# A four-layer graph network on one core: TensorE reports once per step, and four more moves

## The chip, the cores and the metric

The kernel runs on one core of one Trainium2 chip. The metric is the device time of one execution in microseconds (us). The figure for the kernel before is the median of three runs. A profiled execution of it gives the rows below; its times are counted from the start of its span.

## What is computed

Four message-passing layers over 3125 nodes of 64 values and 53125 directed edges, which come sorted by target (`dst`). Each layer normalizes the nodes' values, clamps them at zero, and adds its result to x:

```python
h = jnp.maximum(_layernorm(x, axis=-1), 0.0)
# 1: mean of weighted neighbours
msg = feat[src] * weight[:, None]
neigh_sum = jax.ops.segment_sum(msg, dst, num_segments=n)
rst = feat @ W_self.T + b_self + (neigh_sum / jnp.maximum(deg, 1.0)[:, None] @ W_neigh.T + b_neigh)
# 2: attention with a softmax for each channel over the edges of a target
d = gelu(layer_norm(gelu(layer_norm(x @ Wd1 + bd1)) @ Wd2 + bd2))   # x: 3 values of an edge
logits = w1[target] - w2[source] + d
e = jnp.exp(logits - seg_max[target])
out = jax.ops.segment_sum(e / denom[target] * (w3[source] + d), target, num_segments=m)
# 3: an MLP of [x[row], edge_attr] with batch norm, mean over a target's edges, a second MLP
# 4: plain sum
out = jax.ops.segment_sum(x[src], dst, num_segments=n)
```

## The kernel before

The code numbers the layers 0 to 3 (L0 to L3 in names); the text says layers 1 to 4. The edges are split into two halves, one on each 64 partitions, and walked in NCH = 52 chunks of CH = 512 edges per half. A chunk's source rows come in one of two ways. A *gathered* chunk is fetched by GpSimd with indirect DMAs (`gather_chunk`, L719); TensorE turns it (`l0_in`, L912) so that edges lie along the free dimension. A *multiplied* chunk is made by TensorE: onehot tiles (`make_onehots` on VectorE, `l0_onehot` on ScalarE) are multiplied with the node table, seven tiles u for each half hf (`l0_multiply`, L930; `multiply`, L1106), and the right rows are taken out of four quarters (`l0_first_quarter` on ScalarE, `pick` on VectorE). `MULTIPLIED` (L62) lists these chunks of each layer, `FETCHED` the others.

The sum over a target's edges is a scan along the chunk that starts anew where the target changes (`l0_scan`, L1839; L2270 in layer 4). TensorE turns the scan's result back (`l0_out`, L923), ScalarE copies it out of PSUM (`evacuate`, L1244), SP stores it. At the end of a layer GpSimd fetches the last row of each node (`last_rows`, L758), in groups of blocks of 128 nodes (GROUPS), each of which waits until enough chunks are stored; VectorE merges these in parts a, b and c.

Each engine runs one queue, written out by hand, and waits on semaphores. An instruction that ends a piece of work increments one; this is a *tell*. `past`, `n_scanned` and their like turn a chunk's number into the count to wait for.

**Layer 1** has 52 steps. A step of TensorE: input transposes of chunk c (L920), in steps 2 to 26 a count of the edges of one node block (`l0_count`, L870), the out transposes of chunk c-1 (L927), one unit of the MLP on the edges' attributes that layer 2 needs, and a part of a multiplied chunk (16 or 10 matmuls, L944). A unit u = 2i + k, in `l0_unit`, is: norm transposes of pair i-2 (L908), for even u the second linear layer of pair i-1 (`l0_mlp2`, L898), and the first linear layer of half k of pair i (`l0_mlp1`, L860). There are four units more than chunks, so four steps, `DOUBLE`, take two. VectorE's step: scan, count, pick, message of the next chunk, for odd u the normalization of pair i-1 (`norms2`, L1817 to L1834), onehots. ScalarE's step: squares for the normalization (`squares2`, L1283), evacuation, onehots, `gelu2` (L1290) and `gelu1` (L1278) of the unit, first quarters. mlp1 and the count write the same PSUM bank, which `gelu1` and VectorE's count read.

**Layer 2** has 52 chunks too. GpSimd gathers rows of 128 values for each gathered chunk; ScalarE splits a gathered chunk in two (`l1_split`, L1408); TensorE turns the first half into logits (`l1_logits`, one chunk ahead), adds the other to d (`l1_values`) and turns the two sums back (`l1_out`); VectorE makes the running maxima (`l1_max`, L2056) and sums (L2071 to L2090); ScalarE the exponentials.

**Layer 3** ends with 26 scans of two chunks each (a pair, L2216) in a loop of 13 turns, two slots in a turn; each pair is evacuated and stored, and GpSimd's `last_rows` follows. **Layer 4** works in groups of a multiplied chunk and the gathered ones behind it.

## Time and profile before

| | |
|---|---|
| Median of the runs | 1954.58 us (1954.39 to 1964.43) |
| Profiled execution | 1947.06 us |
| Its span | 1945.2 us, 22511 instructions |
| TensorE busy | 1448.4 us (74%) |
| VectorE busy | 1539.7 us (79%) |
| ScalarE busy | 939.7 us (48%) |
| GpSimd busy | 1273.0 us (65%) |
| Mean granted TensorE clock | 0.87 |
| Chain that ended last | GpSimd 32%, TensorE 24%, VectorE 22%, issue 15% |

The stages on the span's clock: layer 1 from 94 to 524 us, the tables of layer 2 to 609, layer 2 to 1046, layer 3 from 1110 (its edge pass to 1460, the scans to 1527, the nodes to 1612), layer 4 from 1612 to 1915 and its end to 1945. In rows, PE is TensorE's matmuls, PEld its weight loads, DVE VectorE, ACT ScalarE, POOL GpSimd. L and a number is a line of the kernel. The figure in brackets at the end of a timeline row is how long the engine stood idle before it, and what released it.

### The profile page before, as it was taken

How to read it: one execution, taken by the hardware profiler on the slowest of the kernel's cores; microseconds unless marked ns; L12 is line 12 of the kernel's file. 1: busy time of each engine (PE TensorE's matmuls, PEld its weight loads, DVE VectorE, ACT ScalarE, POOL GpSimd, SP SyncE). 2: the span in 40 equal slices, each digit the busy share in tenths (PEclk: the TensorE clock that was granted, in tenths of full speed). 3: DMA queues.
4: the chain of work that ended last, by engine and by line, in shares of the span. 5: the costliest groups of instructions: out<-in, count | busy, mean ns of one | idle time of the engine just before them, and what ended most of it. 6: DMA issues, size and time to landing. Idle time of an engine off the chain costs nothing.

```text
span 1945.2 us, 22511 instructions
## 1 busy us (share of the span) xinstructions
PE 1448.4 (74%) x6831; PEld 1161.8 (60%) x6831; DVE 1539.7 (79%) x2419; ACT 939.7 (48%) x1219; POOL 1273.0 (65%) x1304
## 2 busy tenths in 40 slices
PE   1088887978666776776763299999986539999992
PEld 0077776867554555554552177777765328787882
DVE  6978889767655998998996967777769668999994
ACT  1055554545248776776742144455437414444440
POOL 6877777767215777777776077777750617777776
PEclk8599998989868889888897599999995659999996
DMA  5437773433323565565555134344446413434333
GB/s 133 120 84 187 191 201 103 127 103 113 94 78 94 179 191 173 181 190 168 185 180 158 24 83 99 84 97 94 98 105 209 126 33 75 109 93 109 101 92 75
DMA packets 269791, 240.14 MB, mean 123 GB/s; under 512 B 146060, under 2 KB 215069, under 8 KB 269421
## 3 DMA queue, kind: packets, MB, share of 16 engines
q1 hardware_dynamic: 224189, 171.16, 30.5%
q0 software_dynamic: 41312, 53.83, 13.4%
q10 hardware_dynamic: 4176, 13.78, 1.9%
q8 instruction: 54, 0.88, 0.2%
q14 instruction: 60, 0.49, 0.1%
HBM read 126.46 MB, written 112.17 MB: 123 GB/s over the span
## 4 chain that ended last, share of the span: by engine, by line
POOL 32%; PE 24%; DVE 22%; issue 15%; DMA 3%; ACT 3%; DVEq 0%; POOLq 0%; ACTq 0%; SPq 0%
POOL gathered L723 30%; PE psum L1119 9%; PE psum L944 5%; DVE spare L1867 2%; PE psum L898 2%; POOL arena L775 2%; DVE scan_ring L2216 2%; DVE spare L2216 1%; DMA gathered<-table,idx 1%; PE psum L820 1%; DVE scan_ring L1851 1%; DVE rs L1828 1%; PE psum L1211 1%; PE psum L1066 1%; DMA table<-arena 1%
## 5 line engine op out<-in xcount | busy, mean ns | idle before, releaser
L723 POOL DMA_INDIRECT gathered<-table,idx x1168 | 1144.5, 980 | 541.7 <-issue 360.3
L1867 DVE COPY_PREDICATED spare<-spare,psum 64x512 f32<-64x512 uint8 x372 | 273.8, 736 | 152.0 <-ACT spare L1524 109.4
L1119 PE MATMUL psum<-rounded 128*128 128x512 f32 x1144 | 273.5, 396 | 19.8 <-DVEq L1916 19.8
L1119 PEld LDWEIGHTS psum<-rounded 128*128 128x128 f32 x1144 | 213.5, 190 | 63.5 <-DVEq L1916 20.2
L1524 ACT ACTIVATE spare<-psum 64x512 f32<-64x512 f32 x82 | 48.4, 590 | 296.0 <-PE psum L1119 295.5
L1879 DVE TENSOR_SCALAR_CACHE_REDUCE rounded<-spare,rowcol 128x1024 fp32r<-128x1024 uint16 x144 | 177.5, 1267 | 0.1
L775 POOL DMA_INDIRECT arena<-scan,rowidx x75 | 85.0, 1133 | 114.1 <-issue 83.7
L944 PE MATMUL psum<-rounded 128*128 128x512 f32 x444 | 120.7, 420 | 8.5 <-DVE spare L1867 8.5
L1119 PE MATMUL psum<-rounded_keep 128*128 128x512 f32 x456 | 122.1, 417 | 0.0
L1248 ACT ACTIVATE ostage<-psum 128x512 f32<-128x512 f32 x104 | 60.4, 596 | 113.0 <-PE psum L927 93.6
L944 PEld LDWEIGHTS psum<-rounded 128*128 128x128 f32 x444 | 86.5, 197 | 30.7 <-DVE spare L1867 12.8
L1851 DVE TENSOR_TENSOR_SCAN scan_ring<-keep,scan_ring,psum 128x512 f32<-128x512 uint8 x40 | 51.1, 1278 | 66.4 <-PE psum L920 66.1
L898 PEld LDWEIGHTS psum<-W,arena 128*128 128x128 f32 x416 | 102.1, 327 | 1.7
L1021 PE MATMUL psum<-ident,arena 128*128 128x128 f32 x416 | 73.9, 332 | 38.9 <-DVE arena L2090 38.9
L1119 PEld LDWEIGHTS psum<-rounded_keep 128*128 128x128 f32 x456 | 86.0, 192 | 25.6 <-issue 9.1
L1066 PE MATMUL psum<-rounded 128*128 128x512 f32 x364 | 98.8, 417 | 2.9 <-ACT rounded L1430 2.9
L898 PE MATMUL psum<-W,arena 128*128 128x128 f32 x416 | 100.4, 389 | 0.0
L1032 PE MATMUL psum<-ident,arena 128*128 128x128 f32 x172 | 31.8, 316 | 87.6 <-ACT arena L1414 87.6
L1021 PEld LDWEIGHTS psum<-ident,arena 128*128 128x128 f32 x416 | 63.9, 215 | 50.0 <-DVE arena L2090 49.9
L1066 PEld LDWEIGHTS psum<-rounded 128*128 128x128 f32 x364 | 69.6, 197 | 22.4 <-ACT rounded L1430 6.1
L1032 PEld LDWEIGHTS psum<-ident,arena 128*128 128x128 f32 x172 | 22.4, 160 | 99.3 <-issue 97.4
L1119 PE MATMUL psum<-rounded_spare,rounded_keep 128*128 128x512 f32 x304 | 78.5, 397 | 3.0 <-DVE rounded_spare L1879 3.0
(344 smaller groups left out, 3296.1 us busy)
## 6 DMA issues: line engine op xcount, KB each, us to landing
scan<-ostage SPq DMA_DIRECT2D x130, 256.0 KB, 2.3
scan<-arena SPq DMA_DIRECT2D x52, 512.0 KB, 4.5
gathered<-table,idx POOLq DMA_INDIRECT x1168
spare<-src_row SPq DMA_DIRECT2D x124, 128.0 KB, 5.2
d_mlp<-arena ACTq DMA_DIRECT2D x26, 512.0 KB
arena<-d_mlp SPq DMA_DIRECT2D x52, 256.0 KB, 3.0
maxima<-arena SPq DMA_DIRECT2D x52, 256.0 KB, 3.4
ea<-in_edge_attr SPq DMA_DIRECT2D x104, 128.0 KB
```

The source lines that it names most:

```text
L723: pool.indirect_dma_start(out=out[:, j, hf, :], out_offset=None, in_=tab[layer], in_offset=bass.IndirectOffsetOnAxis(ap=idx[:, j, hf * NCH ...
L775: pool.indirect_dma_start(out=into[:, b * width:(b + 1) * width], out_offset=None, in_=segs[layer], in_offset=bass.IndirectOffsetOnAxis(ap ...
L898: last = nc.tensor.matmul(P[:, 2 + k, j * 128:(j + 1) * 128], y1[k][:, j::J], W[:, WD2, :], start=False, stop=True, skip_group_check=True)
L944: last = nc.tensor.matmul(P[:, (1, 7)[t], :], parts[0][n][:, b:b + 2, :].rearrange("p b d -> p (b d)"), tile(0, m, u)[:, hf * CH:(hf + 1) ...
L1021: last = nc.tensor.transpose(P[:, 3 + n, j * 128:(j + 1) * 128], run[:, j::J], ident[:, :])
L1066: last = nc.tensor.matmul(P[:, 5 + t, :], parts[1][n][:, b:b + 2, :].rearrange("p b d -> p (b d)"), tile(1, m, u)[:, hf * CH:(hf + 1) * CH ...
L1119: last = nc.tensor.matmul(P[:, bank + t, :], parts[layer][n][:, b:b + 2, :].rearrange("p b d -> p (b d)"), tile(layer, m, u)[:, hf * CH:(h ...
L1248: nc.scalar.activation(ostage[k][:, :, :, :].rearrange("p h j d -> p j h d"), P[:, bank, :].rearrange("p (j h d) -> p j h d", h=2, d=D), A ...
L1851: v.tensor_tensor_scan(scanb[k][:, :], keep[:, at(i, k)], made, scanb[1 - k][:, CH - 1:CH], ALU.mult, ALU.add).then_inc(S("scanned", k), 1)
L1867: picked = v.copy_predicated(rows[m % 2][halves[hf], :], quarter[m % 2][halves[hf], q - 1, :], P[halves[q % 2], banks[q // 2], :])
L1879: v.tensor_scalar(tile(layer, m, u), rowb[m % 2], rowcol[:, 0, u:u + 1], None, ALU.is_equal, ALU.add, accum_out=small[:, 6, NB + u:NB + u ...
L2216: v.tensor_tensor_scan(wide[slot][:, :], keep[:, bass.ds(i * (2 * CH), 2 * CH)], arena[:, bass.ds(i * (2 * CH), 2 * CH)], wide[1 - slot][: ...
```

## The change

- *Layer 1.* TensorE no longer tells after each piece. One semaphore, "L0 steps", is told once in a step (the step's mark) on the last of its input, count and out transposes, and once more in a double step, after the first norm transposes. Scan c and count c wait for mark c; squares, gelu2, first quarters and the reuse of onehot tiles for the mark of a later step. The norm transposes go from the front of the unit to the step's end, behind the multiplies. ScalarE's order becomes squares, evacuation, first quarters, gelu2 of the step before, onehots, gelu1. DOUBLE moves.
- *Layer 2.* Logits run two chunks ahead, in two PSUM banks, with three split buffers; ScalarE splits chunk c+2 ahead of the exponential of c, and chunks 0 and 1 in the prologue. One tell per chunk. The multiplied chunks are 3, 9, ..., 51 instead of 1, 7, ..., 49.
- *Layer 3.* The last rows go to `arena` instead of `agg`, and their first wait is for one stored pair per slot instead of eight.
- *Layer 4.* 23 multiplied chunks instead of 22, in other places; one tell per group for the input transposes, one from the second chunk of a group on for the out transposes.
- *Layers 2 and 4.* The onehots' use is told twice in seven tiles.

The diff, with its repetitions left out:

```diff
+NSTEP = NCH + 1
-MULTIPLIED = {0: list(range(7, NCH, 4)), 1: list(range(1, NCH - 1, 6)), 2: [n * NCH // 19 for n in range(19)], 3: [c for c in range(NCH) if c % 12 in (0, 2, 5, 7, 9)]}
+MULTIPLIED = {0: list(range(7, NCH, 4)), 1: list(range(3, NCH, 6)), 2: [n * NCH // 19 for n in range(19)], 3: [n * (NCH - 1) // 22 for n in range(23)]}
-DOUBLE = (37, 41, 45, 49)
+DOUBLE = (37, 42, 45, 48)
+LOT = 4
...
+        l3_groups = [(c, *after(3, m)) for m, c in enumerate(MULTIPLIED[3])]
+        l3_in_of = {c: 1 + n for n, group in enumerate(g for g in l3_groups if g[1:]) for c in group[1:]}
+        l3_out_ends = [c for group in l3_groups for n, c in enumerate(group) if n >= 1 or len(group) == 1]
...
+        def l1_done(c):
+            return S("L1 steps", c % 2), c // 2 + 2
+        def stepped(c):
+            return S("L0 steps"), c + 1 + sum(d < c for d in DOUBLE)
+        def half_stepped(c):
+            return S("L0 steps"), c + 2 + sum(d < c for d in DOUBLE)
+        def step_of(unit):
+            return next(c for c in range(NCH) if unit in UNITS[c])
...
-        wsplit = [a(2 * CH) for _ in range(2)]
+        wsplit = [a(2 * CH) for _ in range(3)]
...
             for slot in range(2):
-                pool.wait_ge(S("L2 pair stored", slot), past(8, 32))
-            last_rows(2, agg, D)
+                pool.wait_ge(S("L2 pair stored", slot), past(1, 32))
+            last_rows(2, arena[:, 0:NV], D)
...
-                    pool.wait_ge(S("in transposed", g % 2), n_in_transposed(3, (g - 4) // 2 + 1))
+                    pool.wait_ge(S("L3 rows in"), l3_in_of[FETCHED[3][g - 4]])
...
-            for c in range(NCH):
+            for c in range(NSTEP):
                 if c in FETCHED[0]:
-                    l0_in(c)
+                    last = l0_in(c)
                 if COUNTED <= c < COUNTED + NB:
                     l0_count(c)
                 l0_ends(c)
                 if c:
-                    l0_out((c - 1) // 2, (c - 1) % 2)
+                    last = l0_out((c - 1) // 2, (c - 1) % 2)
+                last.then_inc(S("L0 steps"), 1)
+                if c == NCH:
+                    break
                 for u in UNITS[c]:
-                    l0_unit(u)
+                    if u % 2 == 0 and 1 <= u // 2 <= NIT:
+                        l0_mlp2(u // 2 - 1)
+                    if u < NCH:
+                        l0_mlp1(u // 2, u % 2)
                 if c == 0:
                     pe.wait_ge(*stage("h0 split"))
                 l0_multiply_after(c)
-            l0_out(NIT - 1, 1)
+                for u in UNITS[c]:
+                    if u >= 4:
+                        last = l0_norm_transpose(u // 2 - 2, u % 2)
+                        if c in DOUBLE and u == UNITS[c][0]:
+                            last.then_inc(S("L0 steps"), 1)
...
-                pe.wait_ge(S("diff made", 1 - k), past(c // 2 + k))
+                pe.wait_ge(S("diff made", k), past(c // 2))
...
-            l1_logits(0)
+            for c in range(2):
+                l1_logits(c).then_inc(S("L1 steps", c), 1)
             for c in range(NCH):
-                if c + 1 < NCH:
-                    l1_logits(c + 1)
+                if c + 2 < NCH:
+                    l1_logits(c + 2)
+                last = l1_values(c)
                 if c:
-                    l1_out((c - 1) // 2, (c - 1) % 2)
-                l1_values(c)
+                    last = l1_out((c - 1) // 2, (c - 1) % 2)
+                last.then_inc(S("L1 steps", c % 2), 1)
                 l1_multiply_after(c)
...
             def gelu1(i, k):
                 act.wait_ge(S("mlp1 made"), 2 * i + k + 1)
-                if i:
-                    act.wait_ge(S("mlp2 made"), i)
...
             def squares2(i):
-                act.wait_ge(S("mlp2 made"), i + 1)
+                act.wait_ge(*stepped(step_of(2 * i + 3)))
...
             def gelu2(i, k):
-                act.wait_ge(S("norm transposed"), 2 * i + k + 1)
+                done_in = step_of(2 * i + k + 4)
+                act.wait_ge(*(half_stepped(done_in) if done_in in DOUBLE and k else stepped(done_in + 1)))
...
-                for hf, ahead in ((0, 4), (1, 2)):
+                for hf, ahead in ((0, 3), (1, 1)):
                     if c + ahead in MULTIPLIED[0]:
                         l0_first_quarter(MULTIPLIED[0].index(c + ahead), hf)
...
-            for c in range(NCH):
-                for u in UNITS[c]:
+            for c in range(NSTEP):
+                for u in UNITS.get(c, []):
                     if u % 2 and 1 <= u // 2 <= NIT:
                         squares2(u // 2 - 1)
                 if c:
                     evacuate(0, (c - 1) // 2, (c - 1) % 2, 6)
+                l0_first_quarters_after(c)
+                if c and UNITS[c - 1][-1] >= 4:
+                    gelu2(UNITS[c - 1][-1] // 2 - 2, UNITS[c - 1][-1] % 2)
+                if c == NCH:
+                    break
                 l0_onehots_after(c)
                 for u in UNITS[c]:
-                    l0_unit(u)
-                l0_first_quarters_after(c)
-            evacuate(0, NIT - 1, 1, 6)
+                    if u < NCH:
+                        gelu1(u // 2, u % 2)
+                if c in DOUBLE:
+                    gelu2(UNITS[c][0] // 2 - 2, UNITS[c][0] % 2)
...
                     l1_split(0)
+                    l1_split(1)
...
                 l1_first_quarters(c)
+                if c + 2 in FETCHED[1]:
+                    l1_split(c + 2)
                 act.wait_ge(S("diff made", c % 2), past(c // 2 + 1))
                 num = soft[c % 2][:, CH:2 * CH]
                 nc.scalar.activation(num, num, ACT.Exp)
-                if c + 1 in FETCHED[1]:
-                    l1_split(c + 1)
...
-                    g = FETCHED[0].index(c)
-                    dve.wait_ge(S("in transposed", g % 2), n_in_transposed(0, g // 2 + 1))
+                    dve.wait_ge(*stepped(c))
                     made = P[:, 5, :]
                 dve.wait_ge(S("scanned", 1 - k), n_scanned(0, i + k))
-                dve.wait_ge(S("out transposed", k), n_out_transposed(0, i))
+                if c >= 2:
+                    dve.wait_ge(*stepped(c - 1))
...
             def l0_counted(c):
-                dve.wait_ge(S("block chosen"), b + 1)
+                dve.wait_ge(*stepped(c))
...
-                dve.wait_ge(S("in transposed", k), n_in_transposed(1, i + 1))
+                dve.wait_ge(*l1_done(c))
...
-                    dve.wait_ge(S("in transposed", g % 2), n_in_transposed(3, g // 2 + 1))
+                    dve.wait_ge(S("L3 rows in"), l3_in_of[c])
                     made = P[:, 4 + g % 2, :]
                 dve.wait_ge(S("scanned", 1 - k), n_scanned(3, i + k))
-                dve.wait_ge(S("out transposed", k), n_out_transposed(3, i))
+                if c >= 2:
+                    dve.wait_ge(S("L3 rows out"), l3_out_of[c - 2])
```

## Rows read from the trace of the kernel before

**Rows 1.** Windows by stage: window, its us, busy us per engine, clock, DMA share, GB/s
```profile
94.00:524.00 430.00, 360.80 (x1779) 307.46 (x1780) 334.36 (x686) 218.60 (x279) 290.29 (x297) 0.93 0.49 134
...
609.00:1046.00 437.00, 312.24 (x1470) 235.95 (x1470) 396.94 (x509) 295.32 (x416) 323.86 (x337) 0.88 0.58 178
...
1612.00:1915.00 303.00, 290.33 (x1410) 241.69 (x1408) 279.60 (x379) 133.43 (x174) 231.39 (x236) 1.00 0.39 98
1915.00:1945.00 30.00, 0.00 (x0) 0.00 (x0) 8.28 (x10) 0.41 (x1) 18.00 (x17) 0.50 0.27 63
```

**Rows 2.** Waits of layer 1: waiting engine and line, releaser, us, times, longest
```profile
DVE scan_ring L1851 <- PE psum L920: 66.1, 19, 7.4
```

**Rows 3.** Timeline, TensorE, layer 4: start, us, operation, count, [idle <- releaser]
```profile
1880.12 6.16 PE L1119 MATMUL psum<-rounded 128*128 128x512 f32 x26
...
1886.91 6.17 PE L1119 MATMUL psum<-rounded 128*128 128x512 f32 x26
```

**Rows 4.** Timeline, TensorE, layer 1, steps 21 to 24
```profile
255.36 0.60 PE L920 MATMUL psum<-ident,arena 128*128 128x128 f32 x4
...
256.17 0.63 PE L927 MATMUL psum<-ident,scan_ring 128*128 128x128 f32 x4
256.64 0.60 PE L908 MATMUL psum<-ident,arena 128*128 128x128 f32 x4
258.06 0.38 PE L860 MATMUL psum<-arena 88*128 88x512 bf16 x1 [0.82 <-DVE tally L1860]
...
262.84 0.66 PE L908 MATMUL psum<-ident,arena 128*128 128x128 f32 x4 [0.81 <-DVE arena L1834]
...
277.65 0.54 PE L870 MATMUL psum<-arena 125*128 125x426 bf16 x2 [1.16 <-ACT arena L1278]
```

**Rows 5.** Timeline, VectorE, layer 1, steps 21 to 25
```profile
256.00 1.28 DVE L1851 TENSOR_TENSOR_SCAN scan_ring<-keep,scan_ring,psum 128x512 f32<-128x512 uint8 x1 [2.69 <-PE psum L920]
...
272.50 0.67 DVE L1858 TENSOR_SCALAR_CACHE_REDUCE arena<-psum,tally 128x425 bf16<-128x425 f32 x1 [1.18 <-PE psum L870]
...
287.90 1.28 DVE L1851 TENSOR_TENSOR_SCAN scan_ring<-keep,scan_ring,psum 128x512 f32<-128x512 uint8 x1 [2.70 <-PE psum L920]
```

**Rows 6.** Timeline, ScalarE, layer 1, steps 22 and 23
```profile
268.38 1.02 ACT L1283 ACTIVATE arena<-psum 128x1024 f32<-128x1024 f32 x1
272.97 0.60 ACT L1248 ACTIVATE ostage<-psum 128x512 f32<-128x512 f32 x1 [3.57 <-PE psum L927]
...
276.82 0.78 ACT L1278 ACTIVATE arena<-psum,cols 128x512 f32<-128x512 f32 x1 [0.46 <-ACT arena L1290]
```

**Rows 7.** Timeline, VectorE, layer 1, scans of steps 33 and 37
```profile
359.16 1.28 DVE L1851 TENSOR_TENSOR_SCAN scan_ring<-keep,scan_ring,psum 128x512 f32<-128x512 uint8 x1 [3.89 <-PE psum L920]
...
387.72 1.28 DVE L1851 TENSOR_TENSOR_SCAN scan_ring<-keep,scan_ring,psum 128x512 f32<-128x512 uint8 x1 [3.10 <-PE psum L920]
```

**Rows 8.** Timeline, TensorE, layer 1, double step 37
```profile
393.98 1.11 PE L908 MATMUL psum<-ident,arena 128*128 128x128 f32 x4 [5.16 <-DVE arena L1834]
...
406.10 5.49 PE L944 MATMUL psum<-rounded 128*128 128x512 f32 x12 [2.52 <-DVE spare L1867]
```

**Rows 9.** Windows: scan 37 to scan 39, scan 41 to scan 43
```profile
387.72:412.26 24.54, 16.86 (x70) 13.90 (x70) 16.25 (x34) 9.23 (x12) 13.47 (x15) 0.72 0.29 91
430.30:446.98 16.68, 14.54 (x66) 13.11 (x66) 12.42 (x25) 8.80 (x12) 11.21 (x12) 0.90 0.37 108
```

**Rows 10.** Timeline, GpSimd, first gathers of layer 2
```profile
603.36 0.94 POOL L723 DMA_INDIRECT gathered<-table,idx  x1 [10.85 <-ACT arena L1414]
...
615.17 0.94 POOL L723 DMA_INDIRECT gathered<-table,idx  x1 [1.67 <-ACT arena L1414]
```

**Rows 11.** Timelines, GpSimd and VectorE, last rows of layer 3
```profile
1509.72 2.98 POOL L775 DMA_INDIRECT arena<-scan,rowidx  x1 [62.93 <-issue]
...
1512.10 2.35 DVE L2216 TENSOR_TENSOR_SCAN scan_ring<-keep,spare,arena 128x1024 f32 x1 [0.15 <-DVE spare L2216]
...
1549.97 0.70 DVE L2023 TENSOR_TENSOR arena<-arena,invdeg 128x512 f32<-128x512 f32 x1 [10.21 <-DMA arena<-scan,rowidx]
```

More of the change, by code:

```diff
@@ L95, in build @@
         ring_unit = {
-            "L0 msg made": 1, "L1 w2 transposed": 1, "L1 split": 1,
+            "L0 msg made": 1, "L1 split": 1,
             "L2 pair scanned": 1, "L2 pair transposed": 1, "L2 pair evacuated": 1, "L2 pair stored": 32,
@@ L137, in many @@
             first = {"rows loaded": 32 * (chunks // 2), "quarters loaded": 32 * (chunks // 2), "quarters picked": chunks,
-                     "first quarter copied": chunks, "onehots used": chunks * NU, "first half multiplied": chunks,
+                     "first quarter copied": chunks, "onehots used": 0, "first half multiplied": 0,
                      "ACT onehots made": chunks * len(ACT_U[0]), "DVE onehots made": chunks * len(DVE_U[0]),
@@ L144, in n_used @@
         def n_used(layer, m, u):
-            n = m * NU + u + 1 - len(onehot[layer])
-            return n if n > 0 else None
+            n = m * NU + u - len(onehot[layer])
+            if n < 0:
+                return None
+            return n + 1 if layer == 2 else n // NU * 2 + (1 if n % NU < LOT else 2)
         def after(layer, m):
@@ L871, in l0_count @@
                                             start=(n == 0), stop=(n == 1))
-                last.then_inc(S("block chosen"), 1)
             def l0_ends(c):
@@ L899, in l0_mlp2 @@
                                                 start=False, stop=True, skip_group_check=True)
-                last.then_inc(S("mlp2 made"), 1)
             def l0_norm_transpose(i, k):
@@ L909, in l0_norm_transpose @@
                                                ident[:, :])
-                last.then_inc(S("norm transposed"), 1)
+                return last
             def l0_in(c):
@@ L927, in l0_out @@
                     last = nc.tensor.transpose(P[:, 6, j * 128:(j + 1) * 128], scanb[k][:, j::J], ident[:, :])
-                last.then_inc(S("out transposed", k), 1)
+                return last
             def l0_multiply(m, hf, blocks):
@@ L947, in l0_multiply @@
                                                     start=(u == 0 and n == 0), stop=(b + 4 >= NB and n == 1))
-                    if hf == 1:
-                        last.then_inc(M(0, "onehots used"), 1)
-                if hf == 0 and blocks.stop == NU:
-                    last.then_inc(M(0, "first half multiplied"), 1)
             def l0_multiply_after(c):
@@ L1035, in l1_logits @@
                     pe.wait_ge(S("L1 quarters picked", 1), m + 1)
-                    last = nc.tensor.matmul(P[:, 0, :], W[:, W2NEG, :], rows[m % 2], start=True, stop=True)
-                last.then_inc(S("L1 w2 transposed", k), 1)
+                    last = nc.tensor.matmul(P[:, 2 * k, :], W[:, W2NEG, :], rows[m % 2], start=True, stop=True)
+                return last
             def l1_values(c):
@@ L1122, in multiply @@
                                                     start=(u == 0 and n == 0), stop=(b + 4 >= NB and n == len(parts[layer]) - 1))
-                    if hf == 1:
+                    if hf == 1 and (layer == 2 or u in (LOT - 1, NU - 1)):
                         last.then_inc(M(layer, "onehots used"), 1)
@@ L1211, in l3_out @@
                     last = nc.tensor.transpose(P[:, 6 + k, j * 128:(j + 1) * 128], scanb[k][:, j::J], ident[:, :])
-                last.then_inc(S("out transposed", k), 1)
+                if 2 * i + k in l3_out_ends:
+                    last.then_inc(S("L3 rows out"), 1)
             def l3_in(c):
@@ L1221, in l3_in @@
                     last = nc.tensor.transpose(P[:, 4 + g % 2, j::J], pair(g % 2, g // 2 % 2, j), ident[:, :])
-                last.then_inc(S("in transposed", g % 2), 1)
+                if c + 1 not in l3_in_of:
+                    last.then_inc(S("L3 rows in"), 1)
             pe.wait_ge(*stage("h3 split"))
@@ L1244, in evacuate @@
             def evacuate(layer, i, k, bank):
-                act.wait_ge(S("out transposed", k), n_out_transposed(layer, i + 1))
+                if layer == 0:
+                    act.wait_ge(*stepped(2 * i + k + 1))
+                else:
+                    act.wait_ge(S("L3 rows out"), l3_out_of[2 * i + k])
                 act.wait_ge(S("scan stored", k), n_scan_stored(layer, i))
@@ L1312, in l0_first_quarter @@
                 if hf == 0:
-                    act.wait_ge(*many(0, "first half multiplied", m + 1))
+                    act.wait_ge(*stepped(multiplied_at(m, 0, NU - 1) + 1))
                     if m >= 2:
@@ L1876, in make_onehots @@
                 for u in blocks:
-                    if n_used(layer, m, u):
+                    if layer == 0 and m * NU + u >= len(onehot[0]):
+                        dve.wait_ge(*tile_free(m, u))
+                    if layer and n_used(layer, m, u):
                         dve.wait_ge(*many(layer, "onehots used", n_used(layer, m, u)))
@@ L2008, in _ @@
             ends_of = {layer: rows_in.rearrange("p (b d) -> p b d", d=D)
-                       for layer, rows_in in ((0, last0), (2, agg[:, 0:NV]), (3, w1n_rows))}
+                       for layer, rows_in in ((0, last0), (2, arena[:, 0:NV]), (3, w1n_rows))}
             def spans_merged(layer, factor):
```

78 lines of the change are left out of this document (32 added, 46 removed).

## The prediction

> **What bounds the kernel now.** I read the stages first. [rows 1] give the busy time of each engine in layers 1, 2 and 4 and in the stretch behind the last. No engine fills layer 1: TensorE works 361 of 430 us, VectorE 334, so a loop of waits between the two sets its length. In layer 2 VectorE works 397 of 437 us, and GpSimd's 344 gathers (eight for each of 43 chunks) follow each other almost without a gap; those two set its pace. In layer 4 TensorE works 290 of 303 us, and behind it GpSimd works 18 us alone.
>
> Then the waits of layer 1 [rows 2]: VectorE's scan stands 66.1 us, in 19 of its steps, for the transposes of its input. The change sits on this wait.
>
> **Telling less often gives nothing by itself.** A tell that goes is an increment on a matmul that runs anyway. [rows 3] are neighbouring blocks of 26 matmuls of layer 4, the first half of a multiplied chunk with one tell and the second with seven: 6.16 and 6.17 us. Six tells make 0.01 us. I take 0 for all of some 520 that go; bounds 0 and -1.
>
> The Trainium skill, "TensorE: Matmul & The Clock Gate", section "The cost: per-tile semaphore tail", counts some 26 ns for every increment. By it the six would make 0.16 us, and all of them an estimate of 14 us less in the sum (about 1976). The trace doesn't agree at this place.
>
> **Layer 1, steps with a count (2 to 26).** Four steps, one with a multiplied chunk, repeat; [rows 4] are TensorE, [rows 5] VectorE, [rows 6] ScalarE from step 21 to 25. I follow the new order with the old durations.
> - Scan 21 waited for the input transposes (from 255.36) and started at 256.00. The step's mark comes behind the out transposes, which end at 256.17 + 0.63: scan at 256.84, +0.84. Behind it on VectorE wait the count, the message and the normalization, all +0.84.
> - The norm transposes (0.47 from start to start, 256.17 to 256.64) leave the place ahead of mlp1, but TensorE was idle 0.82 us there for VectorE's count. They now stand behind the multiplies, ahead of the next input: +0.47 on the path. Nor does the 0.81 us in front of 262.84 go: mlp2, next in the queue, waits for the same normalization, whose input banks it overwrites.
> - So the count of step 23 comes 1.31 us later. VectorE waited for it alone (272.50); now also for the out transposes, 0.47: +1.8. The mark stands at 274.3.
> - ScalarE's queue: before, from the evacuation at 272.97 (two instructions of a onehot and gelu2 between) to the end of gelu1 at 276.82 + 0.78, 4.6 us. Now the squares wait for the mark and stand ahead, 1.02 us (268.38), and a store's issue, 0.3 us of the idle time in front of 276.82, falls into the other step: 274.5 + 1.0 + 4.3 = 279.9. TensorE's count of step 24, which waits for gelu1, moves from 277.65 to 279.9: **+2.25**.
> From there to scan 25 the order holds: 31.9 us (256.00 to 287.90) become 34.2. Six periods: **+13.5 us**. Bounds: the mark alone, 0.84 for each (+5), and 3 for each if all three queues slip (+18).
>
> **Steps 27 to 37.** In steps 27 to 30 the counts become row indices in short VectorE instructions; two more of these loops: 2 x 2.25 = +4.5 (0 to +6). Without a count a period took 387.72 - 359.16 = 28.6 us [rows 7]. There the squares waited for mlp2 only; now they wait for the next step's mark, a whole multiply block of 16 matmuls later, 3.8 us by [rows 3]. VectorE has other work to do first for a part of that: +3 for the one period up to the first double step (0 to +4).
>
> **The double steps.** In them two units of the edge MLP run, and the mlp2 of the even unit waits for a normalization. If the pair is odd then even, that normalization is of the same step: at step 37 TensorE stands 5.16 us before the norm transposes and 2.52 us for the pick after it [rows 8], and the 12 matmuls behind took 5.49 us, 0.46 each, against 0.24 in [rows 3]; the granted clock of the stretch is 0.72 [rows 9]. Doubles with an even-then-odd pair go through. These rows are scan 37 to 39 (odd-even), 24.54 us, and scan 41 to 43 (even-odd), 16.68. The list 37, 41, 45, 49 had two of each; 37, 42, 45, 48 makes all odd-even. The norm transposes behind the multiplies don't help, since mlp2 ahead of the multiplies waits as they did. Two doubles turn: 2 x 7.9 = 16. At 42 and 48 VectorE's pick, 2.5 us by the wait for it in [rows 8] and some 0.5 for the weighting, also stands ahead of the normalization: 2 x 3 = 6. At 37 and 45 gelu2 waits for a half mark, some 0.5 us each: 1. **+23 us** (+8, if the multiplies run beside half of it, to +28).
>
> Layer 1: 13.5 + 4.5 + 3 + 23 = **+44 us** (+13 to +56). Nothing absorbs it: the tables of layer 2 wait for the last scan.
>
> **Layer 2.** TensorE has room, its fewer tells are hidden. SP's load of a chunk of d waits for the whole step, 0.5 us later, but three chunks ahead: 0; the store of maxima behind it the same. The gathers stay 344, eight at each turn. Splits 0 and 1 move into the prologue, so that GpSimd's stalls of 10.85 and 1.67 us [rows 10] shrink to some 1.4: its stream ends **11.1 us** earlier. Against it: split c+2 stands ahead of exp c on ScalarE, so behind the last landing one and a half chunks more of VectorE's work are left; it spends 397 / 52 = 7.6 us on each: +11.4. **0** (-8, if half of that runs ahead after all, to +6).
>
> **Layer 3.** The last rows go into another buffer, so the first one waits for the first stored pair of each slot and not the eighth. GpSimd stood idle 62.93 us before 1509.72 [rows 11]. Scans run every 2.5 us (2.35 + 0.15). The first group's own wait then decides: its four blocks of 128 nodes, of 25, are stored with the fifth turn of two scans, three turns of 5.0 us before the eighth. It starts at 1494.7, and from there follows the stores, some 7.6 us behind each scan; the rows of the second part land at 1541.2. VectorE waited 10.21 us for these until 1549.97, so 8.7 are gained, less 1 us where ScalarE's work in between sets the next: **-7.7** (-9 to -4).
>
> **Layer 4.** Eight gathers less are 8 x (0.94 + 0.30) = 10 us of GpSimd [rows 10]; one more multiplied chunk is 12.3 us of TensorE [rows 3] less 0.5 for its transposes, and TensorE is full. Its last store comes 11 us later while the last rows, which fill the 18 us behind it, could start 10 us earlier; those that need that store still wait. One tell for each group holds scans and gathers back for up to one group, work that is queued ahead: 0. **0** (-5 to +4).
>
> **Sum.** 44 + 0 - 7.7 + 0 = **+36 us**. It is made against the profiled execution, 1947.06 us (span 1945.2 and 1.9 around it): 1983. The median of the runs is 7.5 us above that, 1954.58; with it **1990 us**. All bounds together would be -2 to +59; they don't meet at once, so 1964 to 2008 for this case alone. About 0.5% is what a measurement of this kernel can tell from no change: 1944.8 to 1964.4.
>
> **Rivals.**
> *Faster.* The marks come no later than VectorE does: in 21 of its 40 gathered steps the scan waits for nothing of TensorE [rows 2]. If the slip of step 21 is taken up in such steps before the loop closes, layer 1 keeps its time, and with two chunks' work run ahead in layer 2 that layer gives its 11.1 us: -11.1 - 7.7 = -19, **1936 us**. It decides where VectorE's work in front of a scan ends after the mark. Against it: at 256.00 and 287.90 the scan waited 2.69 and 2.70 us, in each period, so the loop closes through TensorE there. Chance 0.15.
> *Equal.* The multiplies do run beside the doubles' stalls (+8), the counted steps pay the mark alone (+5), and the steps 27 to 37 pay nothing, and layer 2 gives half its 8: 8 + 5 - 4 - 7.7 = +1, **1956 us**. For it: the norm transposes no longer stand in front of the multiplies of a step. Against it: mlp2 does. Chance 0.13.
> *The change does only what it says, and tells had a price on TensorE.* By [rows 3] 0.002 us each, 1 us of the sum; as a page's rule, above. Chance 0.03, inside the slower case.
>
> **Chances.** Slower 0.72, equal 0.13, faster 0.15. The range leaves out the faster case and some of the upper end: 1948 to 2006.
>
> **What would show it.** The counted period grows from 31.9 to 34.2 us, with TensorE's wait for gelu1 in front of the count; VectorE's scans wait for the out transposes (L927); all four double steps show 5 to 8 us of TensorE's idle time, now in front of mlp2 (L898), and a lowered granted clock; layer 1 is 44 us longer. In layer 2 GpSimd's first stall is gone and the stage as long as before. In layer 3 VectorE's wait for the second part is about 1 us. In layer 4 TensorE's last out comes 11 us later in the stage and the end doesn't move. I am wrong if the counted period stays at 31.9, if the multiplies fill the doubles' stalls, or if layer 2 ends 11 us earlier.

## The result, and the profile after

The changed kernel takes 2005.67 us (median of 10 runs, 1992.95 to 2014.78), the kernel before 1954.19 us (10 runs). The ratio is 1.0256, with a 95% interval of 1.0224 to 1.0287: slower by some 50 us, where +36 was forecast. Its profiled execution took 1999.99 us. Lines of the kernel shift: on TensorE the input transposes are L943, the count L895, the out transposes L950, mlp2 L920 and L922, mlp1 L885, the multiplies L967, the norm transposes L931; on VectorE the scan is L1875, its count L1884, the pick L1891, the normalization L1858; on ScalarE gelu1 is L1302, the squares L1307, gelu2 L1315.

The page of the changed kernel, its first line and the chain that ended last:

```profile
span 1998.2 us, 22575 instructions
...
PE 35%; POOL 24%; DVE 21%; issue 12%; ACT 4%; DMA 4%; DVEq 0%; POOLq 0%; SPq 0%; ACTq 0%
```

GpSimd led this chain with 32% before; TensorE leads it now. The windows of the changed kernel answer to [rows 1], cut at the same events:

```profile
85.00:569.00 484.00, 372.21 (x1773) 313.93 (x1774) 333.85 (x686) 219.08 (x279) 294.88 (x303) 0.88 0.44 118
655.00:1099.00 444.00, 320.36 (x1473) 241.85 (x1472) 395.84 (x507) 294.24 (x415) 318.81 (x331) 0.88 0.57 175
1664.00:1980.00 316.00, 302.17 (x1459) 251.50 (x1458) 290.66 (x397) 137.55 (x179) 240.21 (x239) 1.00 0.38 97
1980.00:1998.00 18.00, 0.10 (x1) 0.00 (x0) 7.54 (x9) 0.60 (x1) 6.21 (x4) 0.50 0.28 68
```

Layer 1 takes 484 us instead of 430. TensorE is busy 372 us in it, 11 more, at a mean granted clock of 0.88 instead of 0.93; the rest of the 54 is waiting. Layer 4 is 13 us longer, and the stretch behind it 12 us shorter.

The way from one end to the other, from the timelines of both: layer 1 from scan 0 to scan 51 +53.9 us (425.4 to 479.3); its end to the first gather of layer 2 +1.1; layer 2 from there to the first gather of layer 3 +5.4; layer 3's last rows and node part -6.4; layer 4 and end +0.7. Two more differences lie in code that the change doesn't touch: the setup was 8.8 us shorter in this execution, and the edge pass of layer 3 7.1 us longer; the runs below tell whether they belong to it.

The waits of layer 1 after the change, which answer to [rows 2]:

```profile
ACT arena L1307 <- PE psum L950: 112.3, 26, 6.9
DVE scan_ring L1875 <- PE psum L950: 97.8, 21, 11.4
...
PE psum L920 <- DVE arena L1858: 42.0, 12, 9.5
```

The scan's wait has grown from 66.1 to 97.8 us and is for the out transposes. The squares wait 112.3 us for a later mark of the same kind (17.2 us for mlp2 before). TensorE's wait for the normalization stands in front of mlp2, and is 42.0 us in 12 places. Four counted steps on TensorE, which answer to [rows 4], then on VectorE, to [rows 5]:

```profile
262.15 0.38 PE L885 MATMUL psum<-arena 88*128 88x512 bf16 x1 [2.10 <-DVE tally L1884]
...
267.02 0.38 PE L920 MATMUL psum<-arena 65*128 65x512 bf16 x1 [0.46 <-DVE arena L1858]
...
272.25 1.20 PE L967 MATMUL psum<-rounded_ea,rounded 128*128 128x512 f32 x4 [0.89 <-DVE spare L1891]
...
278.39 0.38 PE L885 MATMUL psum<-arena 88*128 88x512 bf16 x1 [0.92 <-DVE tally L1884]
...
282.54 0.54 PE L895 MATMUL psum<-arena 125*128 125x426 bf16 x2 [0.61 <-ACT arena L1302]
...
288.49 1.20 PE L967 MATMUL psum<-rounded_ea,rounded 128*128 128x512 f32 x4 [0.78 <-DVE spare L1891]
```

```profile
260.10 1.28 DVE L1875 TENSOR_TENSOR_SCAN scan_ring<-keep,scan_ring,psum 128x512 f32<-128x512 uint8 x1 [3.96 <-PE psum L950]
...
294.18 1.28 DVE L1875 TENSOR_TENSOR_SCAN scan_ring<-keep,scan_ring,psum 128x512 f32<-128x512 uint8 x1 [3.98 <-PE psum L950]
```

Scan 21 to scan 25 takes 34.08 us (31.90 before). TensorE stands six times, 5.8 us in all: for VectorE's count (2.10, 0.92), the normalization (0.46), the pick (0.89, 0.78) and gelu1 (0.61); before it stood 3.5 us in the same stretch. The four double steps, which answer to [rows 8]:

```profile
412.86 0.59 PE L920 MATMUL psum<-arena 65*128 65x512 bf16 x1 [6.10 <-DVE arena L1858]
...
471.64 0.59 PE L920 MATMUL psum<-arena 65*128 65x512 bf16 x1 [9.53 <-DVE arena L1858]
...
481.47 0.63 PE L931 MATMUL psum<-ident,arena 128*128 128x128 f32 x4 [0.96 <-ACT arena L1315]
...
504.38 0.59 PE L920 MATMUL psum<-arena 65*128 65x512 bf16 x1 [6.10 <-DVE arena L1858]
...
543.05 0.59 PE L920 MATMUL psum<-arena 65*128 65x512 bf16 x1 [9.13 <-DVE arena L1858]
```

Each of the four waits for a normalization of its own step: 6.10 us at 37 and 45, 9.53 and 9.13 at 42 and 48. Behind the multiplies of step 42 the second norm transposes wait 0.96 us more, for gelu2. The granted clock from each double's scan to the second one behind it is 0.81 to 0.82 (0.72 and 0.90 in [rows 9]). Layer 2 on GpSimd, which answers to [rows 10], with the end of the layer:

```profile
640.10 0.94 POOL L748 DMA_INDIRECT gathered<-table,idx  x1 [1.32 <-ACT arena L1436]
...
1080.65 0.94 POOL L800 DMA_INDIRECT arena<-scan,solo_rowidx  x1 [13.30 <-issue]
...
1108.81 0.94 POOL L774 DMA_INDIRECT arena<-scan,spanidx  x1 [1.81 <-issue]
```

The two stalls at the start have become one of 1.32 us. At the end a new one of 13.30 us has come in front of the last rows. Layer 3's last rows on GpSimd and part b on VectorE, which answer to [rows 11]:

```profile
1553.33 1.38 POOL L800 DMA_INDIRECT arena<-scan,rowidx  x1 [54.67 <-DMA scan<-ea]
...
1601.47 0.69 DVE L2049 TENSOR_TENSOR arena<-arena,invdeg 128x512 f32<-128x512 f32 x1 [1.40 <-DMA arena<-scan,rowidx]
```

The first row comes 32.6 us after the first scan instead of 47.6, and VectorE waits 1.40 us for part b instead of 10.21.

### The profile page after: what moved, and what is told of

The parts are those of the page before. It is cut to its first block, busy times and chain, and to the rows that moved or that the text cites. A ratio compares the mean times of both kernels' runs of the same rounds, so it can differ in the third digit from the quotient of the medians.

```text
span 1998.2 us, 22575 instructions
## 1 busy us (share of the span) xinstructions
PE 1482.2 (74%) x6879; PEld 1185.9 (59%) x6879; DVE 1549.6 (78%) x2435; ACT 942.7 (47%) x1225; POOL 1276.9 (64%) x1296
## 4 chain that ended last, share of the span: by engine, by line
PE 35%; POOL 24%; DVE 21%; issue 12%; ACT 4%; DMA 4%; DVEq 0%; POOLq 0%; SPq 0%; ACTq 0%
POOL gathered L748 24%; PE psum L1140 14%; PE psum L967 7%; DVE spare L1891 3%; DMA gathered<-table,idx 2%; PE psum L922 2%; DVE spare L2243 2%; DVE scan_ring L2243 2%; PE psum L1232 1%; PE psum L845 1%; PE psum L1063 1%; PE psum L950 1%; DVE rs L1852 1%; PE psum L1067 1%; PE psum L931 1%
## 5 line engine op out<-in xcount | busy, mean ns | idle before, releaser
L1891 DVE COPY_PREDICATED spare<-spare,psum 64x512 f32<-64x512 uint8 x378 | 277.9, 735 | 152.4 <-ACT spare L1547 107.1
L1140 PE MATMUL psum<-rounded 128*128 128x512 f32 x1196 | 286.6, 396 | 19.8 <-DVEq L1942 19.8
L1140 PEld LDWEIGHTS psum<-rounded 128*128 128x128 f32 x1196 | 223.6, 190 | 65.8 <-DVEq L1942 20.2
L1905 DVE TENSOR_SCALAR_CACHE_REDUCE rounded<-spare,rowcol 128x1024 fp32r<-128x1024 uint16 x149 | 183.7, 1267 | 0.2
L800 POOL DMA_INDIRECT arena<-scan,rowidx x75 | 93.7, 1249 | 125.2 <-DMA scan<-ea 56.1
L967 PE MATMUL psum<-rounded 128*128 128x512 f32 x444 | 128.7, 441 | 14.0 <-DVE spare L1891 13.7
L1875 DVE TENSOR_TENSOR_SCAN scan_ring<-keep,scan_ring,psum 128x512 f32<-128x512 uint8 x40 | 51.1, 1278 | 98.0 <-PE psum L950 97.8
L967 PEld LDWEIGHTS psum<-rounded 128*128 128x128 f32 x444 | 92.4, 211 | 39.0 <-DVE spare L1891 19.0
L1051 PE MATMUL psum<-ident,arena 128*128 128x128 f32 x172 | 32.4, 322 | 97.9 <-ACT arena L1436 97.9
L922 PEld LDWEIGHTS psum<-W,arena 128*128 128x128 f32 x416 | 102.8, 327 | 2.3
L922 PE MATMUL psum<-W,arena 128*128 128x128 f32 x416 | 101.5, 398 | 0.0
L1085 PE MATMUL psum<-rounded 128*128 128x512 f32 x364 | 95.1, 406 | 2.9 <-ACT rounded L1452 2.9
L1414 ACT ACTIVATE arena<-psum 128x512 f32<-128x512 f32 x104 | 56.1, 591 | 79.1 <-PE psum L1040 79.1
L1063 PE MATMUL psum<-arena,ident 128*128 128x512 f32 x104 | 76.3, 827 | 5.1 <-DVE arena L2114 5.0
```

The lines of the kernel that those rows point to most:

```text
L800: pool.indirect_dma_start(out=into[:, b * width:(b + 1) * width], out_offset=None, in_=segs[layer], in_offset=bass.IndirectOffsetOnAxis(ap ...
L922: last = nc.tensor.matmul(P[:, 2 + k, j * 128:(j + 1) * 128], y1[k][:, j::J], W[:, WD2, :], start=False, stop=True, skip_group_check=True)
L967: last = nc.tensor.matmul(P[:, (1, 7)[t], :], parts[0][n][:, b:b + 2, :].rearrange("p b d -> p (b d)"), tile(0, m, u)[:, hf * CH:(hf + 1) ...
L1063: nc.tensor.matmul(P[:, 1, :], ident[:, :], dch[c % 3], start=True, stop=True)
L1085: last = nc.tensor.matmul(P[:, 5 + t, :], parts[1][n][:, b:b + 2, :].rearrange("p b d -> p (b d)"), tile(1, m, u)[:, hf * CH:(hf + 1) * CH ...
L1140: last = nc.tensor.matmul(P[:, bank + t, :], parts[layer][n][:, b:b + 2, :].rearrange("p b d -> p (b d)"), tile(layer, m, u)[:, hf * CH:(h ...
```

## The experiments

The theory (A): the loss is made in layer 1, where the marks and the norm transposes close a loop later, and in the double steps, whose new list makes all pairs odd then even. Rivals are named where they are tested. Times of layer 1 are distances of VectorE's scans in each profile, in us:

| | 0 to 25 | 25 to 33 | 33 to 37 | 37 to 51 | 0 to 51 |
|---|---|---|---|---|---|
| before | 193.6 | 71.3 | 28.6 | 131.9 | 425.4 |
| changed | 208.7 | 80.5 | 31.9 | 158.2 | 479.3 |
| layer 1's change alone (e1) | 207.9 | 80.5 | 31.9 | 158.3 | 478.6 |
| changed layer 1 once more (e8) | 206.2 | 80.7 | 31.9 | 158.3 | 477.1 |
| layer 1 as before once more (e2) | 193.5 | 72.9 | 28.6 | 133.0 | 427.9 |
| before, new DOUBLE (e3) | 193.4 | 70.7 | 29.2 | 138.5 | 431.8 |
| before, all pairs even then odd (e4) | 193.2 | 72.6 | 28.6 | 133.1 | 427.5 |
| changed, scan and count with own tells (e5) | 202.0 | 79.6 | 31.2 | 158.8 | 471.7 |
| changed, squares with own tell (e6) | 206.2 | 74.8 | 29.4 | 153.4 | 463.7 |
| changed, all own tells (e7) | 201.9 | 73.9 | 29.3 | 152.5 | 457.6 |
| as e7, ScalarE's old order (e10) | 198.7 | 74.1 | 29.7 | 150.7 | 453.2 |

e5, e6, e8 and e10 were executed once each, so only distances inside their profiles are read. Such a distance holds accidents: two profiles of one layer 1 differ by 2.2 us (changed) and 2.5 us (before). Much of this is blocks of multiplies that ran at a lower granted clock in one profile and not in the other. Here are two blocks of 16 multiplies of e7, in steps 8 and 20; the granted clock is 0.69 in the first and 1.00 in the second:

```profile
156.22 5.54 PE L971 MATMUL psum<-rounded 128*128 128x512 f32 x16 [0.89 <-DVE spare L1906]
...
256.44 3.97 PE L971 MATMUL psum<-rounded 128*128 128x512 f32 x16 [0.88 <-DVE spare L1906]
```

Between scans 1 and 25, multiplies that held the next scan back by some 1.6 us in this way are found once in the changed kernel (step 18), in e1 and in e5, twice in e7, and not in e6, e8 and e10. What lowers the clock there is open.

**e1, e2: which layer.** The change was cut in two: e1 has layer 1's part alone, e2 the others alone.

Of e1:

```diff
-DOUBLE = (37, 41, 45, 49)
+DOUBLE = (37, 42, 45, 48)
...
+                last.then_inc(S("L0 steps"), 1)
```

Of e2:

```diff
+            for c in range(2):
+                l1_logits(c).then_inc(S("L1 steps", c), 1)
...
+            last_rows(2, arena[:, 0:NV], D)
```

> The kernel before with the change of layer 1 alone (marks, order, DOUBLE); layers 2 to 4 as before. Theory A (the loss is made in layer 1, by its loops): scan 0 to scan 51 takes 479 us, as in the changed kernel, instead of 425.4; the time is 51 to 54 us above the kernel before (ratio about 1.027). Rival B (layers 2 and 3 give a good part of it): 36 to 44 us above, ratio 1.018 to 1.022.

> The changes of layers 2, 3 and 4 with layer 1 as before. From the two profiles the stages give: layer 2 +5 us, layer 3's last rows -6, layer 4 +1. Theory A: ratio 0.997 to 1.003, GpSimd stands 13 us in front of its last rows of layer 2. Rival B (the parts are worth the 7.7 us and the 11.1 us that the earlier starts give): -8 to -19 us, ratio 0.990 to 0.996.

e1: ratio 1.0261 (1.0228 to 1.0294). e2: 0.9988 (0.9965 to 1.0011). Layer 1 alone makes the loss; the two ratios together give the whole. In e2 layer 3's end gained 8.9 us, and layer 2 lost 7.8 where 5 was expected (below).

**e3, e4: the list of double steps.** One line each in the kernel before.

First e3, then e4:

```diff
-DOUBLE = (37, 41, 45, 49)
+DOUBLE = (37, 42, 45, 48)
```

```diff
-DOUBLE = (37, 41, 45, 49)
+DOUBLE = (38, 41, 44, 49)
```

> The kernel before with one line changed, DOUBLE = (37, 42, 45, 48). Theory A (odd-then-even pairs cost, since mlp2 waits for a normalization of its own step): scan 37 to scan 51 takes 132.0 us before and 152 to 156 now, the whole +20 to +24 us, ratio about 1.011. Rival C (in the changed kernel the norm transposes behind the multiplies make the doubles dear, not the list): within 4 us of before.

> The kernel before with one line changed the other way, DOUBLE = (38, 41, 44, 49), where all four pairs are even then odd. Theory A: two doubles lose 7.9 us each: scan 37 to scan 51 takes 116 instead of 132.0 us, the whole -16 us, ratio about 0.992. Rival C: within 4 us of before.

e3: ratio 1.0048 (1.0030 to 1.0066), scan 37 to 51 +6.6 us, a third of what A said. e4: 1.0017 (0.9994 to 1.0040), +1.2 instead of -16. In e2, whose list is the old one, scan 37 to 51 takes 133.0, so the list makes some 5.5 to 6.6 us, and e4's +1.2 is no loss for certain. A's reason for the doubles falls, and so does the rival that the list does nothing. The stalls for a normalization are there; TensorE in e3 at steps 42 and 48:

```profile
445.28 1.12 PE L908 MATMUL psum<-ident,arena 128*128 128x128 f32 x4 [7.61 <-DVE arena L1834]
...
507.62 1.11 PE L908 MATMUL psum<-ident,arena 128*128 128x128 f32 x4 [7.35 <-DVE arena L1834]
```

but what they cost beyond the kernel before is small, since its own double at 41 isn't free. There, in the kernel before, the second norm transposes wait for gelu2:

```profile
436.21 1.08 PE L908 MATMUL psum<-ident,arena 128*128 128x128 f32 x4 [2.14 <-ACT arena L1290]
```

e4 shows why for an even-then-odd pair, TensorE at step 38:

```profile
404.67 1.09 PE L908 MATMUL psum<-ident,arena 128*128 128x128 f32 x4 [4.26 <-ACT arena L1290]
...
405.62 5.28 PE L944 MATMUL psum<-rounded 128*128 128x512 f32 x12
```

The second norm transposes wait 4.26 us for gelu2 on ScalarE, whose queue stands behind squares of the mlp2 of this same step (they waited 7.22 us for it); the 12 matmuls behind took 5.28 us at a granted clock of 0.56 (0.50 for those of [rows 8]). Each form of pair waits in its double step, one for VectorE, the other for ScalarE.

**e5, e6, e7: the marks.** In the changed kernel, tells of their own are put back; e5 for scan and count, e6 for the squares, e7 for these, gelu2 and first quarters. In e5:

```diff
+                if c:
+                    last.then_inc(S("L0 in"), 1)
...
-                    dve.wait_ge(*stepped(c))
+                    dve.wait_ge(S("L0 in"), FETCHED[0].index(c))
...
-                dve.wait_ge(*stepped(c))
+                dve.wait_ge(S("block chosen"), b + 1)
```

> The changed kernel, in which VectorE's scan and count wait again for tells of their own, on the last input transposes and on the count; everything else keeps the marks. Theory A (the counted loop lost 0.84 us by the scan's later mark, 0.47 by the norm transposes on the path and 1.02 by the squares): the period of four counted steps falls from 34.2 to 33.4 us, scan 0 to scan 51 from 479.3 to some 472. Rival D (the new order of TensorE and ScalarE costs it, not the marks): 34.2 and 479.

Scan 0 to 51: 471.7, as A said. VectorE's scans 21 and 25 in e5:

```profile
263.27 1.28 DVE L1881 TENSOR_TENSOR_SCAN scan_ring<-keep,scan_ring,psum 128x512 f32<-128x512 uint8 x1 [3.16 <-PE psum L944]
...
296.34 1.28 DVE L1881 TENSOR_TENSOR_SCAN scan_ring<-keep,scan_ring,psum 128x512 f32<-128x512 uint8 x1 [3.14 <-PE psum L944]
```

33.07 us, 1.0 less than with the mark (33.4 expected). Then e6:

```diff
+                last.then_inc(S("mlp2 made"), 1)
...
-                act.wait_ge(*stepped(step_of(2 * i + 3)))
+                act.wait_ge(S("mlp2 made"), i + 1)
```

> The changed kernel, in which the squares wait again for a tell of mlp2. Theory A: the period of four counted steps falls from 34.2 to 33.2 us (gelu1 no longer stands behind squares that start at the mark), and in the steps without a count some 2 us of each period come back; scan 0 to scan 51 some 465. Rival D: 34.2 and 479.

The sum is as A said (463.7), but not its place: the counted period is still 34.08 (33.2 expected), scans 21 and 25 in e6:

```profile
266.17 1.28 DVE L1876 TENSOR_TENSOR_SCAN scan_ring<-keep,scan_ring,psum 128x512 f32<-128x512 uint8 x1 [3.96 <-PE psum L951]
...
300.25 1.28 DVE L1876 TENSOR_TENSOR_SCAN scan_ring<-keep,scan_ring,psum 128x512 f32<-128x512 uint8 x1 [3.98 <-PE psum L951]
```

and 13 of the 15.5 us come back behind step 25, where the ways to scans 28, 32 and 36 become 2.7 to 2.8 us shorter each. Ahead of scan 25 nothing does: e8, with all the marks, takes 206.2 us there too. TensorE in e6 shows what took the place of the wait for gelu1:

```profile
287.86 0.53 PE L895 MATMUL psum<-arena 125*128 125x426 bf16 x2
...
289.35 0.38 PE L920 MATMUL psum<-arena 65*128 65x512 bf16 x1 [0.49 <-DVE arena L1859]
```

The count (L895) starts without a wait where it stood 0.61 us; a wait of 0.49 us for the normalization in front of mlp2, where there was none, and 0.10 more for the pick behind it take its place.

e7 has both and the rest:

```diff
+                        else:
+                            last.then_inc(S("norm transposed"), 1)
...
+                if blocks.stop == NU:
+                    last.then_inc(S("L0 half"), 1)
```

> The changed kernel with tells of their own for scan, count, squares, gelu2 and first quarters in layer 1; the new order of TensorE and ScalarE and the list (37, 42, 45, 48) stay. Theory A (late marks): the counted period falls to 32.4 us (31.9 before, and 0.47 for the norm transposes on the path), scan 0 to scan 51 to some 438, near the 431.8 of the kernel before with the new list; the time is 38 to 43 us below the changed kernel, ratio to the kernel before 1.004 to 1.008. Rival D (the order carries the loss): scan 0 to scan 51 above 460, ratio above 1.015.

457.6 us and a ratio of 1.0142 (1.0084 to 1.0200). The counted period misses A's 32.4: three periods take 32.8 to 33.0 us, two, with the slow blocks of steps 8 and 24, 34.4 and 34.5. A's 438 is missed, and rival D's 460 just not reached: by these profiles the marks carry 21.6 of the 53.9 us (some 23 without the slow blocks of both), the list 6.5 (e3), and the order is left with the other 25.8.

**e10: which order.** As e7, with ScalarE's old order too. The norm transposes stay at the step's end, and gelu2 a step later with them; the onehot tiles still wait for the marks.

```diff
-                l0_first_quarters_after(c)
-                if c and UNITS[c - 1][-1] >= 4:
...
                 l0_onehots_after(c)
+                if c and UNITS[c - 1][-1] >= 4:
+                    gelu2(UNITS[c - 1][-1] // 2 - 2, UNITS[c - 1][-1] % 2)
...
+                l0_first_quarters_after(c)
```

> Like the changed kernel with tells of their own, but with ScalarE's old order too (squares, evacuation, onehots, gelu2, gelu1, first quarters at the end); the norm transposes stay at the step's end, the list (37, 42, 45, 48) stays. Scan 0 to scan 51 took 457.6 us with the new ScalarE order and 431.8 in the kernel before with this list. Theory G (the norm transposes at the step's end cost it, twice 0.47 us in a counted period, and the doubles' second pair of transposes waits for gelu2 there): 452 to 460 us, counted period 32.8. Rival H (ScalarE's order costs it): 432 to 442 us, counted period 31.9 to 32.2.

Theory G holds: 453.2 us. Scans 21 and 25 in e10:

```profile
259.45 1.28 DVE L1891 TENSOR_TENSOR_SCAN scan_ring<-keep,scan_ring,psum 128x512 f32<-128x512 uint8 x1 [3.13 <-PE psum L945]
...
292.37 1.28 DVE L1891 TENSOR_TENSOR_SCAN scan_ring<-keep,scan_ring,psum 128x512 f32<-128x512 uint8 x1 [3.17 <-PE psum L945]
```

32.92 us, 1.0 above before, twice the 0.47 of the norm transposes: they stand on the path in two of the four steps (scan 21 to 22 and 24 to 25, each 0.4 us longer than before), not in one. From e3 (same list, old order) to e10 layer 1 loses 21.4 us, 12.2 of them from scan 37 on. No onehot of e10 waits for TensorE, so the place of the norm transposes, with gelu2 behind it, is left as their cause. e7 is 4.5 us longer than e10, but 3.2 of these are the slow blocks of its steps 8 and 24: ScalarE's order is left with 1.3, no more than two profiles of one code differ by.

**e8: layer 2.** The changed kernel with the old list and the early splits.

```diff
-1: list(range(3, NCH, 6))
+1: list(range(1, NCH - 1, 6))
...
                 if c == -1:
+                    l1_split(0)
+                    l1_split(2)
```

> The changed kernel with the old list of layer 2 (1, 7, ..., 49) and the splits of chunks 0 and 2 ahead of the first quarter of chunk 1. Theory A (the last multiplied chunk, 51, holds the memory into which GpSimd fetches its last rows, and the split ahead of the exponential adds a chunk and a half behind the last landing): GpSimd's 13.3 us in front of its last rows fall to under 2, its first stalls stay under 4; from the start of GpSimd's gathers to its span rows layer 2 takes 10 us less than in the changed kernel (489.7), some 480. Rival E (the last scan sets the end whatever the list): within 3 us of 489.7.

GpSimd in e8, the last gather, the first last row and the span rows:

```profile
1072.65 0.94 POOL L748 DMA_INDIRECT gathered<-table,idx  x1 [0.30 <-issue]
1073.90 0.94 POOL L800 DMA_INDIRECT arena<-scan,solo_rowidx  x1 [0.30 <-issue]
...
1104.66 0.94 POOL L774 DMA_INDIRECT arena<-scan,spanidx  x1 [4.48 <-issue]
```

The 13.3 us are gone, and from the first gather to the span rows it is 481.0 us (489.7). Over all profiles this stretch is 482.7 to 490.4 with the old layer 2 (5 profiles, mean 486.0), 489.7 to 498.6 with the changed one (6, mean 493.2), 481.0 and 485.0 with e8's (2). So the change costs some 7 us here. That the old list with the early splits wins some 3 isn't shown: of its two profiles one lies among the first group. Nor is the list's part told from the splits', which e8 changed with it. From the last gather to the span rows it is 27 to 30 us in the first group and 40 to 42 in the second, 32 and 35 in the third.

**e9: the price of a tell.** In layer 4 of the kernel before:

```diff
+                            if layer == 3 and (t or n):
+                                last.then_inc(S("block chosen"), 1)
```

> The kernel before with some 19 more tells in every block of 26 matmuls of layer 4 (each matmul but the last of a tile's group increments a semaphore on which nobody waits), 44 blocks. Theory A (a tell is free on TensorE): the block stays at 6.0 us from start to start (6.16 to 6.17 us in the rows), layer 4 from first to last scan at 300 to 302 us, ratio 0.997 to 1.003. Rival F (an increment holds TensorE; by the page some 26 ns each, an estimate): 0.5 us more in each block, 22 us in all, ratio 1.011.

Ratio 1.0007 (0.9984 to 1.0029). Two neighbouring blocks on TensorE in e9, which answer to [rows 3]:

```profile
1890.33 6.16 PE L1121 MATMUL psum<-rounded 128*128 128x512 f32 x26
...
1897.12 6.17 PE L1121 MATMUL psum<-rounded 128*128 128x512 f32 x26
```

6.16 and 6.17 us, as with one and with seven tells. The section "The cost: per-tile semaphore tail" of the Trainium skill's page "TensorE: Matmul & The Clock Gate" would make 0.5 us of these 19 increments (an estimate from its 26 ns); in this stream of matmuls the trace doesn't show it.

**e11: a better kernel.** Layer 1 as before, layer 2 as in e8, layers 3 and 4 as changed.

Against the changed kernel, beside layer 1:

```diff
-1: list(range(3, NCH, 6))
+1: list(range(1, NCH - 1, 6))
...
+                    l1_split(0)
+                    l1_split(2)
```

> Layer 1 as before; layer 2 with logits two ahead, the old list 1, 7, ..., 49 and the splits of chunks 0 and 2 ahead of the first quarter of chunk 1; layers 3 and 4 as changed. From the stages of the runs so far: layer 2 from first gather to span rows 481 us (486 in the runs with the old layer 2), layer 3 from first scan to layer 4's first scan 144 (150.9), layer 4 +0.5. Theory A: -11 us, ratio 0.993 to 0.996. Rival (layer 2's gain is an accident of one run): -6 us, 0.997.

1941.83 us, ratio 0.9924 (0.9899 to 0.9948): 0.8% below the kernel before, clear of no change, and 3% below the changed one. Its profile places the gain in part: layer 3 from its first scan to layer 4's 143.4 us (150.7 before). Layer 2 took 485.0 us in this execution, which at 1950.26 us was the longest of the six, so the rest of the 14 us isn't located.

## Why the prediction came out as it did

The direction and the range held, at its upper end (2005.67 in 1948 to 2006); the likeliest time was 16 us short. Its steps:

- **Tells are free**: shown by e9 for the matmuls of layer 4.
- **Counted steps, +13.5**: 15.1 measured, 1.5 of which is the slow block of step 18 (12.6 in e8), and +2.25 for each period is 2.2. But one term of this sum was wrong and two were too small: the scan's mark 0.84 (1.0 by e5), the norm transposes 0.47 (1.0 by e10, twice on the path), the squares ahead of gelu1 1.02 (0 by e6). That the sum fits is partly luck.
- **Steps 27 to 37, +7.5**: 12.5 (9.2 and 3.3; the 9.2 are from scan 25 on, and 7.6 against e2). The step "two more of these loops: 2 x 2.25" failed: in steps 28 and 32 the squares, waiting for the next mark, cost 2.7 to 2.8 us each, which e6 gives back. The last period, +3, measured +3.3.
- **Double steps, +23**: 26.3, for another reason. "Two doubles turn: 2 x 7.9" is the step that failed. The list alone costs 5.5 to 6.6 (e3), where 16 and 6 were forecast, and turning all pairs to even then odd gains nothing (e4). The stalls in front of mlp2 are there, 6 and 9 us against 5.2 and 8.2 forecast. The norm transposes behind the multiplies, taken at no cost, make some 12 (e10 less e3): they stand ahead of the next input, and in each double of e10 the second ones wait 0.96 us for gelu2. The marks add the rest, 7.5. I compared a turned double with the cheapest one (41), whose price lay partly in its neighbours: from scan 41 to 44 the kernel before takes 23.9 us (25.2 in e2) and e3 28.6, so that the turn costs 3 to 5 us there and not 7.9.
- **Layer 2, 0**: +5.4 in the profile, some +7 over all. The first stalls went as forecast (10.85 and 1.67 to 1.32). The gather stream ends only 5.6 us earlier in the mean (451.7 against 457.3 from first to last gather), and the tail grew by 13 us, not 11.4. What I had not seen is the wait of 13.3 us: GpSimd's last rows go into memory that the onehots of the last multiplied chunk use, and that chunk is now 51. e8 shows it by the list. How much of the tail it makes alone is not shown, since e8 moved the splits too.
- **Layer 3, -7.7**: -6.4 in the profile, -6 to -7 in most of the others. VectorE's wait for part b fell from 10.21 to 1.40 us, as forecast. The 26 scans take 1.6 us more in all (64.2 for 62.6 from first to last). GpSimd's fetches beside them aren't the cause: the loss starts at the third scan, ahead of the first fetch, and e2 and e11, with the same layer 3, don't have it (62.6 and 62.5). What makes it stays open.
- **Layer 4, 0**: +0.7. The last scan comes 12.9 us later against the first (11 forecast), the end doesn't move.
- **Setup and edge pass** weren't part of the sum, and aren't of the change. In 13 profiles layer 3 takes 348.5 to 349.4 us from its first gather to its first scan in five, and 356.1 to 359.6 in eight; e1 and e9, with the old layer 3, are among the long ones, e6 and e8 among the short. The first scan at 85.5 us is found in the changed kernel's profile alone (92.3 to 96.0 in the others looked at).
- **Bounds and rivals**: the bounds as stated add up to -10 and +62, not to -2 and +59; the range given doesn't rest on them. The faster rival needed slack in front of VectorE's scans, but scans 21 and 25 wait 3.96 and 3.98 us where they waited 2.69 and 2.70. The equal one needed +8 in the doubles and nothing in steps 27 to 37; these took 26.3 and 12.5.

What remains open: of the 3.4 us that e10 loses against e3 between scans 25 and 33, some 1.6 are sixteen multiplies of step 28 at a lower clock (5.7 us for 4.1), as in e2 with the old order; the rest, and what of the doubles' 12 us is not their waits for gelu2 (four of 0.96 us), is argued only.

## What to carry to other kernels

A tell cost nothing here on matmuls that ran anyway; what cost was the consumer that waited for a later one. Before a coarse mark replaces fine ones, follow each consumer once around its loop, and count each piece that was moved in every step in which it lands on the path. A list that says which chunks take another path also says until when their memory is held; look who waits for the last of them.

## What was not expected of the hardware

The last gather of a long series can land some 7 to 9 us later from one execution to the next. At the end of layer 3's edge pass TensorE waited 8.9 us for it in the changed kernel and 1.75 us in the kernel before, though the gathers were issued at the same distances (333.3 and 333.1 us from first to last). In the 13 profiles this wait is 1.5 to 1.8 us in five and 8.6 to 11.0 in eight, and both groups hold old and changed code of layer 3. It is as large as the gain of layer 3's change, and one profile of each kernel would have booked it to the change.
